# Flamingo, two layers on one core: V Wo of the next pair ahead of each part of the scores in the second attention's unit

## The edit

In each of the three hand-written orders, the call for V Wo goes ahead of the call for the part of the scores that it stood behind. GpSimd's and SyncE's orders, the prologue and the tail are as before. On ScalarE the first V Wo of a unit thereby also goes ahead of the splits of weights that stand behind the scores' copy.

```diff
@@ pe_unit1
             pe_p1T(pe, jj, i, last)
             if ahead2:
+                pe_vw(pe, jj, i // 2 + 1, i % 2 * 2)
                 pe_s1(pe, jj, i + 2, 0)
-                pe_vw(pe, jj, i // 2 + 1, i % 2 * 2)
             if ahead3:
                 pe_q1(pe, jj, i + 3, 0)
             pe_o1(pe, jj, i, 0)
             if ahead2:
+                pe_vw(pe, jj, i // 2 + 1, i % 2 * 2 + 1)
                 pe_s1(pe, jj, i + 2, 1)
-                pe_vw(pe, jj, i // 2 + 1, i % 2 * 2 + 1)
@@ ac_unit1
             ac_p1T(ac, jj, i)
             if ahead2:
+                ac_vw(ac, jj, i // 2 + 1, i % 2 * 2)
                 ac_cross(ac, jj, i + 2, 0)
...
-            if ahead2:
-                ac_vw(ac, jj, i // 2 + 1, i % 2 * 2)
             if not (last and i + 1 >= UNITS1):
                 ac_exp1(ac, jj, i + 1)
...
             if ahead2:
+                ac_vw(ac, jj, i // 2 + 1, i % 2 * 2 + 1)
                 ac_cross(ac, jj, i + 2, 1)
-                ac_vw(ac, jj, i // 2 + 1, i % 2 * 2 + 1)
@@ ve_unit1
             ve_p1T(ve, jj, i)
             if ahead2:
+                ve_vw(ve, jj, i // 2 + 1, i % 2 * 2)
                 ve_s1(ve, jj, i + 2, 0)
-                ve_vw(ve, jj, i // 2 + 1, i % 2 * 2)
             if not (last and i + 1 >= UNITS1):
                 ve_rec1(ve, jj, i + 1)
             if ahead3:
                 ve_q1(ve, jj, i + 3, 0)
             ve_add1(ve, jj, i, 0)
             if ahead2:
+                ve_vw(ve, jj, i // 2 + 1, i % 2 * 2 + 1)
                 ve_s1(ve, jj, i + 2, 1)
-                ve_vw(ve, jj, i // 2 + 1, i % 2 * 2 + 1)
```

## What the kernel has to compute

```python
x = x + tanh(g_xattn[1]) * xattn(layernorm(x), ctx, mask, ...)

def xattn(h, c, mask, q_proj_w, k_proj_w, v_proj_w, o_proj_w, q_norm_w, k_norm_w):
    q = (h @ q_proj_w.T) -> 32 heads of 128;  k, v = (c @ k_proj_w.T), (c @ v_proj_w.T) -> 8 heads of 128
    q, k = rmsnorm(q, q_norm_w), rmsnorm(k, k_norm_w)
    scores = q @ k.T / sqrt(128) + mask              # 256 x 64 for each batch and head
    out = softmax(scores) @ v                        # four query heads share one KV head
    return out -> (256, 4096) @ o_proj_w.T
```

## The kernel as it stood

| | us |
|---|---|
| median of 3 runs | 1520.15 (1519.91 to 1520.46) |
| the profiled execution, its own time | 1519.7 |
| its span in the profile | 1517.5 |
| TensorE busy | 1503.8 |
| VectorE busy | 1055.1 |
| ScalarE busy | 800.9 |
| GpSimd busy | 517.5 |

### Its profile

How to read it: one execution, slowest core, us unless ns; L and a number is a source line. 1 busy time by engine, 2 the same in 40 slices (tenths; PEclk the granted TensorE clock), 3 DMA queues, 4 the chain that set the end, 5 groups by cost and what they waited for, 6 DMA issues and landing times.

```text
span 1517.5 us, 23309 instructions
## 1 busy us (share of the span) xinstructions
PE 1503.8 (99%) x8624; PEld 1325.0 (87%) x8624; DVE 1055.1 (70%) x2268; ACT 800.9 (53%) x1622; POOL 517.5 (34%) x397
## 2 busy tenths in 40 slices
PE   9999999999999999999999999999999999999999
PEld 8888888888888888888888889899999999988887
DVE  4787778876788677888841516888888888884233
ACT  6554455544455454545543334656656665665443
POOL 4121111211112111111254445767766775640000
PEclk9999999999999999999999999999999999999999
DMA  5000100001000000000033234111111210003332
GB/s 189 29 15 29 42 29 17 26 15 42 29 29 28 15 15 29 29 22 14 29 105 104 83 118 126 43 42 57 56 43 43 70 43 22 18 15 73 73 73 90
DMA packets 102488, 74.62 MB, mean 49 GB/s; under 512 B 33904, under 2 KB 89200, under 8 KB 102384
## 3 DMA queue, kind: packets, MB, share of 16 engines
q1 hardware_dynamic: 102384, 73.23, 16.4%
HBM read 71.12 MB, written 2.10 MB: 48 GB/s over the span
## 4 chain that ended last, share of the span: by engine, by line
PE 96%; DVE 2%; ACT 1%; POOL 0%; DMA 0%; issue 0%; SPq 0%; DVEq 0%; POOLq 0%; ACTq 0%
PE bank_a L517 20%; PE bank_s L517 9%; PE bank_b L517 8%; PE bank_s L562 7%; PE bank_t L1592 6%; PE bank_b L626 6%; PE bank_t L626 6%; PE bank_t L1222 5%; PE bank_t L517 4%; PE bank_s L1547 4%; PE bank_t L599 3%; PE bank_t L1581 3%; PE bank_s L613 2%; PE bank_s L610 2%; PE bank_s L611 2%; PE bank_s L599 2%
## 5 line engine op out<-in xcount | busy, mean ns | idle before, releaser
L1112 POOL TENSOR_TENSOR prob<-prob,ones 128x256 f32<-128x256 f32 x64 | 39.3, 614 | 579.9 <-ACT prob L831 579.9
L517 PE MATMUL bank_a<-xT_hi,wq_hi 128*128 128x256 f32 (+1 forms) x504 | 169.1, 335 | 0.9 <-DVE xT_lo L496 0.6
L517 PE MATMUL bank_a<-xT_hi,wq_lo 128*128 128x256 f32 (+1 forms) x504 | 168.9, 335 | 0.0
L517 PE MATMUL bank_a<-xT_lo,wq_hi 128*128 128x256 f32 (+1 forms) x504 | 168.8, 335 | 0.0
L957 DVE TENSOR_REDUCE nmax<-bank_s 128x1 f32<-128x320 f32 x256 | 115.5, 485 | 71.2 <-PE bank_s L562 71.2
L831 ACT ACTIVATE prob<-bank_s,nmax 128x320 f32<-128x320 f32 x256 | 133.9, 535 | 27.2 <-DVE nmax L957 27.2
L886 ACT ACTIVATE oT_hi<-bank_s 128x512 fp32r<-128x512 f32 x62 | 37.1, 598 | 142.9 <-PE bank_s L613 142.9
L517 PEld LDWEIGHTS bank_a<-xT_hi,wq_hi 128*128 128x128 f32 x504 | 95.4, 189 | 13.3 <-DVE xT_lo L496 1.1
L517 PEld LDWEIGHTS bank_a<-xT_lo,wq_hi 128*128 128x128 f32 x504 | 95.4, 189 | 11.1
L517 PEld LDWEIGHTS bank_a<-xT_hi,wq_lo 128*128 128x128 f32 x504 | 95.4, 189 | 9.7
L985 DVE SCALAR_TENSOR_TENSOR x_sb<-bank_b,gain,x_sb 128x512 f32<-128x512 f32 x128 | 94.9, 741 | 0.4 <-PE bank_b L626 0.3
(11 more groups left out here) (339 smaller groups left out, 4878.7 us busy)
## 6 DMA issues: line engine op xcount, KB each, us to landing
stage<-in_wq SPq DMA_DIRECT2D x16, 512.0 KB, 3.9
stage<-in_wo SPq DMA_DIRECT2D x16, 512.0 KB, 3.5
stage<-in_wq1T SPq DMA_DIRECT2D x16, 512.0 KB, 3.7
stage<-in_wo1T SPq DMA_DIRECT2D x16, 512.0 KB, 3.7
stage<-in_wg0T SPq DMA_DIRECT2D x22, 256.0 KB, 3.0
stage<-in_wu0T SPq DMA_DIRECT2D x22, 256.0 KB, 3.4
stage<-in_wd0T SPq DMA_DIRECT2D x22, 256.0 KB, 3.5
stage<-in_wg1T SPq DMA_DIRECT2D x28, 128.0 KB, 2.4
```

Source lines behind the costliest of these rows:

```text
L517: mm = pe.matmul(out_ap, a(c), b(c), start=first and c == chunks[0] and n == 0, stop=last and c == chunks[-1] and n == len(passes) - 1)
```

## Expected

TensorE, busy 1503.8 of 1517.5 us, bounds the kernel. Waits of 2.6 + 2 × 3.75 + 1.2 + 1.3 = 12.6 us bring 1519.7 to 1532.3, plus 0.45 for the median: 1532.7 us (1529 to 1536; 8 in 10: 1525 to 1539.5).

## On the chip

Slower: a run takes 0.85% more time than it did.

| | before | after |
|---|---|---|
| median, us | 1520.11 (1519.91 to 1520.46, 4 runs) | 1532.24 (1532.07 to 1532.58, 4 runs) |
| ratio | | 1.0085 (95% interval 1.0073 to 1.0097) |
| span of the profiled execution, us | 1517.5 | 1530.5 |
| TensorE / VectorE / GpSimd busy, us | 1503.8 / 1055.1 / 517.5 | 1508.3 / 1044.3 / 517.3 |

The change makes the kernel 0.8% slower, 12.1 us by the medians (the ratio puts it at 0.85%); 1532.7 us was forecast. Of the views, first the page's busy times and those by stretch, in the columns of the earlier trace rows.

What follows compares the result with a forecast made beforehand.

Steps and rivals of the forecast that it cites:

- TensorE bound, nothing to gain: Second attention's loop: TensorE busy 300.00 of 300 us; at most 13.7 us to give back in the whole program.
- The closed chain over GpSimd: Maximum to next maximum through q_var and GpSimd's three steps: 11.93 us becomes 13.36, above a plain unit's 12.23.
- The first half free: Unit's first half, ScalarE and VectorE: maximum to add stays 5.47 us, splits covered by 0.8 us; cost taken at 0.
- From the late maximum to the add to TensorE: Late maximum delays the add, and TensorE's second half (L1592) waits: some 12 times, 0.6 to 1.1 us each.
- The port between VectorE and GpSimd: Shared SBUF ports: q_var stays 0.16 us, power follows in 0.24; 0.5 us more only if a split still runs.
- The sum: Losses by pair of heads: first 2.6, two full pairs 3.75 each, fourth 1.2, tail 1.3; 12.6 us in all.
- The tail: After the loop: maximum 1.31 us late, delaying GpSimd's normalization and TensorE's transposes; 1.3 us, bounds 0 and 1.3.
- signs against me: Wrong if maxima still follow at 12.25 us, TensorE waits ahead of scores or V Wo, or granted clock leaves 1.00.
- my slack of 0.18 us a unit: Lateness of the add that TensorE's second half bears in plain units: 0.18 us; 0.25 more in units 4 and 6.
- absorption: Rival: q_var's delay vanishes in VectorE's idle time, 2 us a unit; time stays at 1520.2 us; chance 0.11.
- splits outlasting their cover: Rival: GpSimd's splits still run when q_var is due, 7 us more, 1539.7 us; chance 0.08.
- the granted clock: Rival: frequent short gaps lower TensorE's clock from 2.4 to 1.2 GHz; 1557 us and over; chance 0.02.

Runs made afterwards that it cites:

- e4: Changed kernel with GpSimd's addition of the mask left out, the maximum waiting for the scaling instead: 1518.91 us, ratio 0.9999 to the kernel before.
- e5: Kernel before, in its own order, with GpSimd adding the mask a second time: 1545.17 us, ratio 1.0167.
- e2: Kernel before with only the second V Wo of a unit moved ahead of its scores, on all three engines: 1536.07 us, ratio 1.0114.
- e1: Changed kernel with the second V Wo of a unit back behind its scores, only the first staying ahead: 1520.46 us, ratio 1.0005.
- e9: Changed kernel without VectorE's normalization of the rows of K in unit 3, its semaphore still counted up: ratio 1.0088 to the kernel before.
- e3: Changed kernel with VectorE's order alone put back in both halves, TensorE and ScalarE keeping the new order: 1529.85 us, ratio 1.0073.
- e7: Changed kernel with VectorE's maximum behind the low part of the transposed probabilities and the first two low parts of V Wo: 1534.41 us, ratio 1.0100.
- e8: Kernel before with VectorE's maximum one instruction later, behind the low part of the transposed probabilities: 1524.58 us, ratio 1.0031.

## Looking back

### Why the prediction was right, step by step

- **TensorE bound, nothing to gain: right.** The loop was full before, and no kernel here beat the one before by more than the measurement tells.
- **The closed chain over GpSimd: right, and shown.** Maxima at 13.25 us against 13.36 worked out, nearly all waiting for the mask; taken away by 1.3 us on GpSimd (e4), the loss goes, and put in there without any move (e5), a loss comes. The 0.11 us between is the reordered first half: maximum to add was counted as 5.47 unchanged and is 5.39, and e2, where that half is as before, has the 13.36. One thing was read too simply: "just below 12.23: hence no wait before" holds for plain turns, but in units with two splits GpSimd's own order was the longer way already (12.7 us between the maxima of units 0 and 4 before), and the longer units behind them took it up.
- **The first half free: right alone, not together with the second.** e1 is within 0.05% of before, with splits that did outlast their cover in unit 0. But the half was taken at 0, and with the second half moved it is worth 4 us (e2 against the changed kernel). "No new wait" on TensorE was wrong in one place: in the loop's first unit the first V Wo waits 0.66 us for a low part, where the stall of 1.07 us at the add is gone; that pair lost 2.55 us, as summed.
- **From the late maximum to the add to TensorE: right in place and size** (waits ahead of L1592, unit table). I had given 0.6 to 1.1 us a wait and 11 in sum; the bracketed idle times are 0.7 at most and 7.2, since they leave out what the modelled ends cover. The loss by the starts is what fits. In three more places than before TensorE waited ahead of the scores (0.15 to 0.21 us each), and in one more ahead of V Wo, both of which I had named as signs against me: VectorE's late scores reach TensorE as well, a little ahead of the add.
- **The port between VectorE and GpSimd: half.** `q_var` was 0.16 us long and the power followed at once in units 0 and 1, as taken. But only one direction was thought of. In the new order the normalization of K stands right behind `q_var` and holds up GpSimd's power by 0.37 us (e9). The Trainium skill, page "SBUF — State Buffer", section "Who interferes with whom", says that a VectorE instruction with two inputs in SBUF contends with a GpSimd instruction that reads SBUF, and that the one which starts first keeps the port. The runs agree on who waits: the power began with 0.51 us of VectorE's instruction left (1123.38 to 1123.89) and took 0.37 us longer. For the other direction e1 has 1.07 us instead of 0.16 for a `q_var` that met a split.
- **The sum: the fourth pair mis-sized, and smaller errors that cancel.** For the fourth pair, 1.2 us was taken from the other pairs' table. But its unit 2 has no rows of K, as there is no next pair, so it is 12.24 long and wins nothing back: units 2 and 3 lost 0.60 and 1.01 us, and the pair 2.60, 1.4 more than counted. In the full pairs unit 3 takes 14.00 instead of the 13.36 counted, so unit 4 lost 1.26 instead of 0.88; against that stand the shorter chain (1.00 and 1.02 instead of 1.13) and 0.35 instead of 0.57 in unit 6. Forecast 12.6, measured 13.7 in the transposes, 13.0 in the span, 12.1 in the medians. Part of the closeness of the last is luck.
- **The tail: right**, 1.27 of 1.31 us, at the forecast place: transposes after GpSimd's normalization.

```profile
1345.23 1.04 POOL L2134 TENSOR_TENSOR prob1n<-prob,rinv 128x512 f32<-128x512 f32 x1 [1.70 <-DVE rinv L1957]
...
1346.33 0.66 PE L1565 MATMUL bank_t<-ident,prob1n 128*128 128x128 f32 x4 [0.77 <-POOL prob1n L2134]
```

- **What it left out: the second closed chain.** It was not needed for the forecast, as it stayed at about 12.1, but my slack of 0.18 us a unit is close to what it leaves below 12.23 (0.15); that they are the same was not tried. It made three expectations miss (e3, e7, e8).

Of the rivals, absorption is refuted by e4 and e5 and by the waits; splits outlasting their cover didn't come in the changed kernel (the power follows `q_var` within 0.24 us in units 0, 1 and 5, where two splits are made), though it did in e1; the granted clock stayed at 1.00 with 17 waits of 0.15 to 0.77 us on TensorE from the loop's first transposes to 1346.33 us.

### What to carry to other kernels

In a pipelined loop, look for closed chains: from an instruction through the other engines back to itself, one turn later. An engine may be idle 2 us a turn and still have no room, if the chain through it is as long as the turn. So before an independent step is moved ahead of another, ask what is written by the one that now comes later and which loop that closes; and when one chain has been cut, compute the next one before expecting the gain. Count special turns (the last pair, with less work in it) on their own: slack that other work gives is gone where that work is.

### What the runs showed of the hardware that was not expected

GpSimd's power on 8 columns took 2.02 us instead of 1.65 when VectorE had begun an instruction with two SBUF operands 0.17 us before it (0.68 us long), and 1.65 without that instruction (e9). Moving two low parts of V Wo ahead of the scores shortened VectorE's stretch from maximum to add from 5.47 to 5.39 us with the same instructions. By the starts, the step from the reciprocal to the low part of Q took 0.12 us instead of 0.23 and that low part 0.56 instead of 0.61, while the scores took 1.37 instead of 1.29; why was not tried.
